# A recommender's batch-norm tail cut by halves between VectorE and ScalarE, with spare products on TensorE

### What is the reference?

```
_, hs = scan(gru_step, zeros(512, 128), r_e)                 # 50 steps
att = sigmoid(prelu(prelu(unit @ att_W1 + b1) @ att_W2 + b2) @ att_W3 + b3)   # unit: state and candidate
h_final, _ = scan(aug_step, zeros(512, 128), (hs, att))      # 50 steps
bn(x)    = (x - mean(x, 0)) / sqrt(var(x, 0) + 1e-5) * g + b # over the batch
prelu(x) = where(x >= 0, x, a * x)
z1 = prelu(bn(concat([u_e, c_e, h_final]) @ dnn_W1 + dnn_b1))   # 512 x 128
z2 = prelu(bn(z1 @ dnn_W2 + dnn_b2))                            # 512 x 64
return z2 @ dnn_W3 + dnn_b3
```

### What does the change do?

The opening gets three spare products into `ps_au` around the second turn of rows. Both layers of the head now hold their two halves in two banks each. DVE takes the statistics of each half when PE has made it. PReLU is written as a line plus a scaled relu: a*x + (1-a)*relu(x) has the same value as x + (1-a)*relu(-x), and the latter form is used. DVE makes the line x, ACT makes relu(-x) with scale `fall` = -gain, and PE multiplies the line by the weights and the relu by the weights times (1-a), adding both in PSUM. While ACT works on one half, DVE works on the other. Four spare products follow the first layer's product and four the second's; the last addition goes by halves. The scaled weights are made in the second closing step.

```diff
+            for layer, (parts, left, right, _, _) in enumerate(layers):
...
-                nc.scalar.activation(std[0:parts], aggr[0:parts, 1:2], ACT.Sqrt, bias=eps[0:parts]).then_inc(std_ready, 1)
+                nc.scalar.activation(std[on], aggr[on, 1:2], ACT.Sqrt, bias=eps[on]).then_inc(std_ready, 1)
+                act.wait_ge(lines_made, layer + 1)
+                nc.scalar.activation(dn[on, RIGHT], right[on, RIGHT], ACT.Relu, bias=offset[on], scale=fall[on])\
+                    .then_inc(fold_ready, 1)
+                act.wait_ge(line_ready, 2 * layer + 1)
+                nc.scalar.activation(dn[on, LEFT], left[on, LEFT], ACT.Relu, bias=offset[on], scale=fall[on])\
+                    .then_inc(fold_ready, 1)
...
+            def scale_rest():
+
+                dve.wait_ge(dnn_loaded, 48)
+                for f, a in enumerate((DNN_A1, DNN_A2)):
+                    last = nc.vector.tensor_scalar(rest[:, f:f + 1], col(a), -1.0, 1.0, ALU.mult, ALU.add)
+                last.then_inc(rest_made, 1)
+                dve.wait_ge(rest_made, 1)
+                nc.vector.tensor_scalar(d2_rest[:], d2[:], rest[:, 0:1], None, ALU.mult)
+                nc.vector.tensor_scalar(d3_rest[:], d3[:], rest[0:H2, 1:2], None, ALU.mult).then_inc(rest_made, 1)
...
-                link(nc.vector.bn_stats(stats[on], ps[on]))
+                nc.vector.bn_stats(stats[on, 0, :], first).then_inc(dnn_step, 1)
+                dve.wait_ge(ready, 2)
+                nc.vector.bn_stats(stats[on, 1, :], last).then_inc(dnn_step, 1)
...
-                for cols in HALVES:
-                    link(nc.vector.tensor_scalar(dy[on, cols], ps[on, cols], gain[on], offset[on], ALU.mult, ALU.subtract))
-                    link(nc.vector.tensor_scalar(dn[on, cols], dy[on, cols], 0.0, col(a, parts), ALU.min, ALU.mult))
-                    nc.vector.scalar_tensor_tensor(out=dst[on, cols], in0=dy[on, cols], scalar=0.0, in1=dn[on, cols],
-                                                   op0=ALU.max, op1=ALU.add).then_inc(dnn_made, 1)
...
+                nc.vector.tensor_scalar(fall[on], gain[on], -1.0, None, ALU.mult).then_inc(lines_made, 1)
+                dve.wait_ge(dnn_step, 5 * layer + 5)
+                nc.vector.tensor_scalar(dy[on, LEFT], left[on, LEFT], gain[on], offset[on], ALU.mult, ALU.subtract)\
+                    .then_inc(line_ready, 1)
+                dve.wait_ge(fold_ready, 2 * layer + 1)
+                nc.vector.tensor_scalar(dy[on, RIGHT], right[on, RIGHT], gain[on], offset[on], ALU.mult, ALU.subtract)\
+                    .then_inc(line_ready, 1)
...
-            nc.vector.tensor_scalar(y[:], ps_x[0:1, :], col(DNN_B3, 1), None, ALU.add).then_inc(y_ready, 1)
+            nc.vector.tensor_scalar(y[:, RIGHT], ps_nx[0:1, RIGHT], col(DNN_B3, 1), None, ALU.add).then_inc(y_ready, 1)
+            dve.wait_ge(dnn3_done, 2)
+            nc.vector.tensor_scalar(y[:, LEFT], ps_au[0:1, LEFT], col(DNN_B3, 1), None, ALU.add).then_inc(y_ready, 1)
...
+            mm(ps_au[:], w[:, W_HN, :], h[:, RING - 1, :], start=True, stop=True)
             turn_x(0, 1)
+            for _ in range(2):
+                mm(ps_au[:], w[:, W_HN, :], h[:, RING - 1, :], start=True, stop=True)
...
+            def keep_warm(times):
+
+                for _ in range(times):
+                    mm(ps_nh[:, LEFT], w[:, W_DH, :], cand_t[:, LEFT], start=True, stop=True)
+
             pe.wait_ge(score_ready, -(-T // G))
-            mm(ps_att[0:H2, :], bias_rows[:, P:P + H2], ones[:], start=True, stop=False)
-            for p, cols in enumerate(HALVES):
+            pe.wait_ge(hhat_ready, aug_count(T - 1, 1))
+            pe.wait_ge(rest_made, 2)
+            mm(ps_att[0:H2, LEFT], bias_rows[:, P:P + H2], ones[:, LEFT], start=True, stop=False)
+            mm(ps_a[0:H2, RIGHT], bias_rows[:, P:P + H2], ones[:, RIGHT], start=True, stop=False)
+            for p, (cols, ps) in enumerate(((LEFT, ps_r), (RIGHT, ps_x))):
                 pe.wait_ge(ah_ready, aug_count(T - 1, p))
...
+                mm(ps[:, cols], w[:, W_DH, :], ah[:, (T - 1) % 2, cols], start=False, stop=True).then_inc(dnn1_done, 1)
+            keep_warm(4)
+            for layer, (block_, rest_, parts, left, right, done) in enumerate((
+                    (d2, d2_rest, P, ps_att[0:H2, LEFT], ps_a[0:H2, RIGHT], dnn2_done),
+                    (d3, d3_rest, H2, ps_au[0:1, LEFT], ps_nx[0:1, RIGHT], dnn3_done))):
+                on = slice(0, parts)
+                pe.wait_ge(line_ready, 2 * layer + 1)
+                mm(left, block_[:], dy[on, LEFT], start=layer == 1, stop=False)
+                pe.wait_ge(fold_ready, 2 * layer + 1)
+                mm(right, rest_[:], dn[on, RIGHT], start=layer == 1, stop=False)
+                pe.wait_ge(line_ready, 2 * layer + 2)
+                mm(right, block_[:], dy[on, RIGHT], start=False, stop=True).then_inc(done, 1)
+                pe.wait_ge(fold_ready, 2 * layer + 2)
+                mm(left, rest_[:], dn[on, LEFT], start=False, stop=True).then_inc(done, 1)
+                if layer == 0:
+                    keep_warm(4)
```

More of the change, by code:

```diff
@@ L80, in recommender @@
         d3 = sb("d3", [H2, 1])
+        rest = sb("rest", [P, 2])
+        d2_rest = sb("d2_rest", [P, H2])
+        d3_rest = sb("d3_rest", [H2, 1])
         identity = sb("identity", [P, P])
@@ L136, in recommender @@
         dn = sb("dn", [P, B])
-        dz1 = sb("dz1", [P, B])
-        dz2 = sb("dz2", [H2, B])
-        stats = sb("stats", [P, 6])
+        stats = sb("stats", [P, 2, 6])
         aggr = sb("aggr", [P, 2])
@@ L145, in recommender @@
         rstd = sb("rstd", [P, 1])
+        fall = sb("fall", [P, 1])
         gain = sb("gain", [P, 1])
@@ L187, in recommender @@
         ah_hi_ready, ah_lo_ready = map(sem, ("ah_hi_ready", "ah_lo_ready"))
-        rh_ready, su_ready, keep_ready, take_ready, ah_ready, constants_set, dnn_made = map(
-            sem, ("rh_ready", "su_ready", "keep_ready", "take_ready", "ah_ready", "constants_set", "dnn_made"))
+        rh_ready, su_ready, keep_ready, take_ready, ah_ready, constants_set = map(
+            sem, ("rh_ready", "su_ready", "keep_ready", "take_ready", "ah_ready", "constants_set"))
         dnn1_done, dnn2_done, dnn3_done, dnn_step, var_ready, std_ready, y_ready, stored = map(
             sem, ("dnn1_done", "dnn2_done", "dnn3_done", "dnn_step", "var_ready", "std_ready", "y_ready", "stored"))
+        rest_made, lines_made, line_ready, fold_ready = map(sem, ("rest_made", "lines_made", "line_ready", "fold_ready"))
         def col(c, parts=P):
@@ L246, in run @@
                 step(LOOPS, k)
+        LEFT, RIGHT = HALVES
+        layers = ((P, ps_r, ps_x, BN1_G, BN1_B), (H2, ps_att, ps_a, BN2_G, BN2_B))
         block = ctx.enter_context(nc.Block())
@@ L279, in _ @@
                         .then_inc(spread[j], 16)
-            sp.wait_ge(y_ready, 1)
+            sp.wait_ge(y_ready, 2)
             sp.dma_start(out, y[:]).then_inc(stored, 16)
@@ L425, in _ @@
             run(act, step)
-            for layer, parts in ((0, P), (1, H2)):
+            for layer, (parts, left, right, _, _) in enumerate(layers):
+                on = slice(0, parts)
                 act.wait_ge(var_ready, layer + 1)
-                nc.scalar.activation(std[0:parts], aggr[0:parts, 1:2], ACT.Sqrt, bias=eps[0:parts]).then_inc(std_ready, 1)
+                nc.scalar.activation(std[on], aggr[on, 1:2], ACT.Sqrt, bias=eps[on]).then_inc(std_ready, 1)
[5 more added lines that the diff above has]
+                    .then_inc(fold_ready, 1)
         @block.vector
@@ L506, in step @@
                 slot = k % RING
+                if isinstance(i, int) and t == T + 1:
+                    scale_rest()
                 if not opening(i, k) and exists(i, k + 1):
@@ L603, in _ @@
             run(dve, step)
[L606 to L616, removed]
+            for layer, ((parts, left, right, g_, b_), ready) in enumerate(zip(layers, (dnn1_done, dnn2_done))):
@@ L617, in _ @@
                 on = slice(0, parts)
+                first, last = (left[on, LEFT], right[on, RIGHT])[::1 - 2 * layer]
                 dve.wait_ge(ready, 1)
-                link(nc.vector.bn_stats(stats[on], ps[on]))
+                nc.vector.bn_stats(stats[on, 0, :], first).then_inc(dnn_step, 1)
+                dve.wait_ge(ready, 2)
+                nc.vector.bn_stats(stats[on, 1, :], last).then_inc(dnn_step, 1)
+                dve.wait_ge(dnn_step, 5 * layer + 2)
                 nc.vector.bn_aggr(aggr[on], stats[on]).then_inc(var_ready, 1)
@@ L621, in _ @@
                 dve.wait_ge(std_ready, layer + 1)
[L622 to L625, removed]
-                for cols in HALVES:
-                    link(nc.vector.tensor_scalar(dy[on, cols], ps[on, cols], gain[on], offset[on], ALU.mult, ALU.subtract))
-                    link(nc.vector.tensor_scalar(dn[on, cols], dy[on, cols], 0.0, col(a, parts), ALU.min, ALU.mult))
```

(23 more changed lines are left out.)

### What does the profiler show before the change?

The page is one execution under the profiler, slowest core; times in us unless marked ns, Lnnn a source line. Parts: engine busy times, 40 slices in busy tenths (PEclk is TensorE's granted clock), DMA queues, the critical chain, the costliest instruction groups (busy, mean ns, idle before and its releaser), DMA issues.

```text
span 555.4 us, 7333 instructions
## 1 busy us (share of the span) xinstructions
PE 526.4 (95%) x2275; PEld 365.9 (66%) x2275; DVE 496.1 (89%) x826; ACT 315.6 (57%) x500; POOL 252.2 (45%) x269
## 2 busy tenths in 40 slices
PE   3787999999999999999999999999999999999983
PEld 1543676776776776767766767767767767756660
DVE  6568899999999999999999999999999999998666
ACT  1343665665666665666656656656656656654450
POOL 6777745555365463553643645644555453000000
PEclk9899999999999999999999999999999999999995
DMA  5323510422512412322224234223104216002100
GB/s 116 51 49 50 119 29 25 106 23 31 103 24 30 98 30 51 71 34 79 44 33 94 29 28 96 33 24 100 33 19 104 28 25 107 1 1 77 39 1 0
DMA packets 15739, 28.26 MB, mean 51 GB/s; under 512 B 5302, under 2 KB 5687, under 8 KB 15724
## 3 DMA queue, kind: packets, MB, share of 16 engines
q0 software_dynamic: 6656, 13.64, 18.3%
q1 hardware_dynamic: 9068, 14.44, 8.2%
HBM read 27.96 MB, written 0.11 MB: 51 GB/s over the span
## 4 chain that ended last, share of the span: by engine, by line
PE 81%; DVE 8%; POOL 4%; issue 3%; ACT 2%; DMA 1%; DVEq 0%
PE ps_a L766 6%; PE ps_a L650 4%; PE ps_au L651 4%; PE ps_au L650 4%; PE ps_au L652 4%; PE ps_z L650 4%; PE ps_a L652 4%; PE ps_a L651 4%; PE ps_z L652 4%; PE ps_z L651 4%; PE ps_x L641 4%; POOL rows L307 3%; PE ps_att L697 2%; PE ps_r L735 2%; PE ps_a L754 2%
## 5 line engine op out<-in xcount | busy, mean ns | idle before, releaser
L307 POOL DMA_INDIRECT rows<-recent_emb,idx_now x200 | 216.0, 1080 | 54.4 <-issue 47.7
L339 POOL TENSOR_TENSOR pace<-identity 128x1 f32<-128x1 f32 x41 | 23.9, 582 | 153.5 <-DVE h L556 153.5
L398 ACT ACTIVATE n<-n_pre,sm 128x512 f32<-128x512 f32 x50 | 36.2, 725 | 54.9 <-DVE n_pre L521 54.7
L353 ACT ACTIVATE x_hi<-ps_x 128x512 fp32r<-128x512 f32 x50 | 29.6, 592 | 39.1 <-PE ps_x L641 39.1
L766 PE MATMUL ps_a<-rh,w 128*128 128x512 f32 x90 | 45.9, 591 | 0.0
L407 ACT ACTIVATE au<-ps_au,sm 128x512 f32<-128x512 f32 x50 | 34.4, 689 | 18.2 <-PE ps_au L652 17.6
L411 ACT ACTIVATE h_hi<-h 128x512 fp32r<-128x512 f32 x50 | 31.6, 631 | 22.3 <-DVE h L556 21.1
L404 ACT ACTIVATE ar<-ps_a,sm 128x512 f32<-128x512 f32 (+1 forms) x50 | 32.8, 655 | 20.1 <-PE ps_a L754 10.2
L482 DVE TENSOR_TENSOR x_lo<-ps_x,x_hi 128x512 fp32r<-128x512 f32 x50 | 34.3, 685 | 9.7 <-ACT x_hi L353 9.7
L420 ACT ACTIVATE hhat<-ps_a,sm 128x512 f32<-128x512 f32 x45 | 31.0, 688 | 19.1 <-PE ps_a L766 17.9
L545 DVE SCALAR_TENSOR_TENSOR zn<-z,n 128x512 f32<-128x512 f32 x50 | 34.5, 690 | 6.9 <-ACT n L398 6.8
(11 more groups left out here) (185 smaller groups left out, 1394.5 us busy)
## 6 DMA issues: line engine op xcount, KB each, us to landing
score_all<-score_dram SPq DMA_DIRECT2D x50, 256.0 KB, 3.8
rows<-recent_emb,idx_now POOLq DMA_INDIRECT x200, 3.7
w<-weights SPq DMA_DIRECT2D x1, 512.0 KB, 3.7
w<-weights SPq DMA_DIRECT2D x1, 256.0 KB, 3.5
score_dram<-score SPq DMA_DIRECT2D x13, 8.0 KB
w<-weights SPq DMA_DIRECT2D x1, 192.0 KB, 2.5
idx_raw<-recent_idx SPq DMA_DIRECT2D x1, 100.0 KB, 2.1
w<-att_w SPq DMA_DIRECT2D x1, 64.0 KB, 3.2
```

Source lines behind the costliest of these rows:

```text
L307: nc.gpsimd.indirect_dma_start(rows[:, k % RING, c, :], None, recent_emb, bass.IndirectOffsetOnAxis(ap=idx_now[:, (k // AHEAD) % 2, k % AH ...
L398: nc.scalar.activation(n[:], n_pre[:], ACT.Tanh, bias=col(IH_N)).then_inc(n_ready, 1)
```

### What were the times without the change?

| | value |
|---|---|
| median of 3 runs | 556.95 us |
| profiled execution, its own time | 557.25 us |
| its span in the profile | 555.4 us |
| PE, DVE, ACT, GpSimd busy | 95%, 89%, 57%, 45% of the span |
| granted PE clock, mean | 0.986 |
| last half of the last state `ah` made (DVE) | about 540.8 us after the start |
| first statistics, then second statistics start | 541.65, 547.48 us |
| final bias addition on DVE, 1 x 512 | 553.12 us, takes 0.74 us |
| store of `out` issued | 553.88 us |
| ACT on half a bank out of PSUM (128 x 256) | 0.47 us |
| ACT table load ahead of the square root | 539.20 us, takes 1.28 us |
| two PE passes of a float32 product, 128 x 512, full clock | 0.86 us |

### What did the forecast say?

The opening was taken as bound by GpSimd's gathers, the tail by one dependent chain after the last state. Tail savings of 3.7 us less 0.3 us for semaphore hops, 3.4 us, gave 553.5 us, range 552.6 to 554.9.

### What happened to the run time?

The kernel now needs 0.58% less time.

The changed kernel takes 554.59 us, the median of seven runs (553.88 to 556.09), against 557.21 us of the kernel before in the same comparison (seven runs, 556.53 to 560.03). The ratio is 0.9942, 95% interval 0.9923 to 0.9961, which is 2.2 to 4.3 us of 557.21. The profiled execution took 554.74 us, its span is 552.9 us, against 557.25 and 555.4 us before.

The account below looks back on a forecast made before the run.

Parts of the forecast that it names:

- DVE's instructions, two layers: Tail, PReLU of both layers: DVE makes only two lines while ACT runs the relu, saving 1.35 us twice, 2.7 us.
- PE's products behind them, two layers: Tail: PE adds a product per half, but at full clock instead of 0.50; about the same time, 0.1 us saved.
- statistics by halves, twice: Tail: statistics start on the first half while PE makes the second, saving 0.3 us twice.
- final addition by halves: End of the tail: the final addition of 0.74 us, made by halves, gives 0.3 us.
- added semaphore hops: Tail: added semaphore hops cost about 0.3 us, taken off the 3.7 us saved.
- The opening is worth zero: Opening: a faster PE still waits for gathered rows landing at 37.83 us, so the gain counts as zero.
- The other way out: Tail: half clock despite spare products, plus three 1.28 us ACT table loads, about 559 us; chance of slower 0.03.

### Why the prediction came out right in sum, and where its terms were wrong

The forecast was 553.5 us in a range of 552.6 to 554.9, about 3.4 us faster than before. Measured were 554.59 us against 557.21, ratio 0.9942 (0.9923 to 0.9961). Direction and range were right; the forecast was 1.1 us too fast, and its sum for the head (3.4 us forecast, 3.32 us measured) came out close because terms that missed, missed on both sides. That is in part luck.

The main cause of the gain is the head's last chain of work, which became 3.32 us shorter (13.38 to 10.06 us from the last state's first product to the end of the final addition), and it took two parts of the change together. With the spare products of the tail left out of the changed kernel its time is that of the kernel before (557.76 us, ratio 1.0000, 0.9982 to 1.0018), and its head takes 12.84 us: the rewrite alone gives 0.54 us. With the spare products alone added to the kernel before the head takes 12.49 us: the full clock alone gives 0.89 us (555.94 us, ratio 0.9981). The sum of both alone is 1.43 us; together they give 3.32 us. The reason shows in the timeline: the rewrite turns DVE's six wide instructions per layer into two, with ACT's two beside them and PE's four products in a row behind them. At full clock the products start 0.43 to 0.48 us apart, at half clock up to 0.86 us; the four of layer 2 then took 3.57 us, more than the 2.66 us that DVE's six had taken.

The prediction's sum has five terms for the head, and each can be read from the two timelines, before and after. DVE's part runs from its first line of a layer to the end of its last wide instruction, PE's from there to the end of the last product.

| term, us saved | forecast | measured |
|---|---|---|
| DVE's instructions, two layers | 2.7 | 2.97 (2.70 to 1.20, 2.66 to 1.19) |
| PE's products behind them, two layers | 0.1 | -0.38 (1.17 to 1.33, 1.06 to 1.28) |
| statistics by halves, twice | 0.6 | 0.53 |
| final addition by halves | 0.3 | 0.27 |
| added semaphore hops | -0.3 | -0.07 |
| sum | 3.4 | 3.32 |

Point by point:

- "The opening is worth zero, since PE waits for gathered rows at 37.8 us." Right as far as the times can tell. The changed kernel without the three spare products of the opening took 554.49 us (ratio 0.9949, 0.9932 to 0.9966), with them 554.59 us (0.9942); added alone to the kernel before they gave ratio 1.0009 (0.9991 to 1.0026). PE waited 2.53 instead of 1.84 us for the same rows. The prediction did not have two things. The clock between 20 and 30 us was full in all four profiled kernels with these products and 0.83 in three of four without them, but full in the fourth, so that they hold the clock there is not shown. And the longer wait has a risk: in five profiled runs PE waited 2.53 to 3.02 us there, and in two of them the clock fell behind the wait, which made the first closing step 1.25 us later in one of them than in a run that had begun the same turn of rows at the same time.
- "PReLU on two engines saves 1.35 us per layer, 2.7 us." The mechanism was right, and DVE's own part shrank even more, by 2.97 us in two layers. This is not what the chain gained by the split. With PReLU put back on DVE, everything else of the change kept, layer 1 took 3.85 us from its first line to its last statistics instead of 2.99 us, and the head 12.16 us, of which 0.42 us is one product at half clock: the split is worth 1.7 us. The missing 1.3 us is PE's: four products follow one another behind the first line of layer 1, and the last one ends 1.33 us after DVE's last line, where with PReLU on DVE one product ended 0.70 us after it.
- "PE adds a product per half, but at full clock, so two halves take about the same time, 0.1 us saved in all." This is the term that was mis-sized. The full clock gave back 0.9 us with the old head, the added products cost 1.3 us, and together the products take 0.38 us more. With DVE's part it makes 2.6 us saved, where 2.8 us were forecast.
- "Statistics by halves save 0.3 us twice, the final addition by halves 0.3 us." Right for the first statistics (1.87 to 1.60 us). For the others the run with PReLU on DVE stands against the one with the tail's spare products alone: layer 1 took 3.85 instead of 4.12 us, 0.27 us less; layer 2 took 4.23 instead of 4.07 us, which is 0.26 us less once the 0.42 us of the half-clock product is taken off. About 0.8 us in all, 0.9 forecast.
- "Added semaphore hops cost 0.3 us." Too much: the two stretches with the square root, where the tiny instruction for the negated gain was added, grew by 0.07 us together. That instruction starts while the one before it still runs (544.02 us, behind one of 0.22 us that began at 543.88).
- A cost that the prediction did not have: the bias, user and candidate products of the second closing step, made by halves, cost 0.42 us on the path. The kernel before with this part alone changed needed 3.51 us for the stretch from the first of them to the second pass of the next wide product, instead of 3.10 us. The six start 0.52 to 0.63 us apart, the three wide ones 0.96 and 1.05 us apart.
- The other way out, half clock in spite of the spare products and a table load before each ACT function, about 559 us, did not come. The clock was full until 550 us, and the only table load of the tail was the one of 1.28 us ahead of the first square root, as before. The Trainium skill, page "ScalarE: Activation LUTs", section "Table sets: the hidden batching unit", says that cheap functions such as relu are part of every table set. By that rule a relu behind a square root needs no load; the trace agrees, with relus of 0.56 us straight behind it and no second load.

Counted by the runs instead, each run with a further part of the change than the one before, the terms of the head are 0.89 us for the clock, 0.75 us for halves of statistics and addition (12.49 to 12.16 us, and 0.42 us for the product at half clock), and 1.68 us for the split of PReLU: 3.32 us. Against them stand 0.42 us for the fixed products and 0.38 us by which the profiled run was late before the first closing step, which leaves 2.5 us, the difference of the spans. These two are most of the 1.1 us by which the forecast was too fast; 0.26 us more is the kernel before, which took 557.21 us here and 556.95 us when the forecast was made. The 0.38 us was not isolated. 0.17 us of it lie in the gathered rows that came later (38.00 instead of 37.83 us); the same turn started between 36.78 and 38.01 us in the runs of this study, so it may be chance. The changed kernel without the opening's spare products began its first closing step at 509.35 us, 0.05 us later than the kernel before, so what comes behind the opening is not the source.

### What carries over to other kernels?

When work of a dependent tail is moved from DVE to PE, the clock that PE has there is part of the price: read the granted clock of that stretch first, and cost the new chain at both levels. Here the rewrite was worth 0.5 us at a falling clock (13.38 to 12.84 us) and 2.4 us at the full one (12.49 to 10.06 us). A saving on the engine that ended the chain counts only down to what the next engine in it now needs. Faster work ahead of a wait for a transfer gave nothing here and made the wait longer, from 1.84 to 2.53 us. Halving wide products for a later overlap had a price of its own, 0.42 us for three products or about 0.14 us for each product split, as PE was on the path.

### What did the runs show of the hardware that was not expected?

Half the clock doubled the distance of the products: float32 products of 256 columns, two PE instructions each, started 0.43 us apart at full clock in the changed kernel (1.00 granted, the level of 2.4 GHz) and 0.85 us apart at half without the tail's spare products (0.50, the level of 1.2 GHz). The Trainium skill, page "TensorE: Matmul & The Clock Gate", section "Wait — 56ns, not 53.3ns?", gives N ÷ 1.2 GHz and N ÷ 2.4 GHz plus 2.5 ns from one matmul's start to the next. The Trainium skill, page "FP8 and Floating Point Precision", section "TensorE Precision Notes", counts four passes through the array for true float32. Four times 256 columns by that rule is an estimate of 0.44 us at full clock and 0.85 us at half; the trace agrees with both.

What PE did before the clock fell in the tail: without the spare products there PE was busy 2.80 us of the 5 us from 540 to 545 us, its last wait before layer 1's products was 2.32 us, and the clock fell behind the first of them. Nearly the same wait does not always end the same way: behind the wait for gathered rows in the opening it fell after 2.59 us of idleness in one run (0.66 granted from 37 to 42 us, 1.90 us for a product of 1.02 us) and after 3.02 us in another, and held after 2.53 us in one run and 2.57 us in two. Of ten runs without the tail's spare products one took 554.83 us, at a mean clock of 0.995, and nine took 556.37 to 559.10 us at 0.985 to 0.991. It may be that the clock held in the tail of that one run without the spare products; no trace of it shows this.

ACT's relu of a half out of PSUM with a scale and a bias per partition took 0.56 us, where its sigmoid and tanh of a half took 0.47 us. Since DVE's line of 0.54 us runs beside it, this cost nothing here; why it is longer was not tried.
